# Loads of the adjacency and U3 on ScalarE's queue, a one-pass normalisation, and a first aggregate and U3 product by batch, in a three-step gated graph network on eight cores

**Trace summary.** One profiled execution on the slowest core, in us unless ns is written; L12 is line 12 of the kernel. 1 busy time (PEld: TensorE's weight loads), 2 busy tenths in 40 slices (PEclk: granted clock), 3 DMA queues, 4 the chain that ended last, 5 costly groups with the idle time before them and its releaser, 6 DMA issues.

```text
span 124.2 us, 1884 instructions; the slowest of 8 cores (120.2 to 124.2 us)
## 1 busy us (share of the span) xinstructions
PE 111.6 (90%) x570; PEld 94.4 (76%) x570; DVE 85.1 (69%) x155; ACT 60.3 (49%) x99; POOL 13.5 (11%) x20
## 2 busy tenths in 40 slices
PE   4916999999999999999999999999999995999920
PEld 3706988888988788987888878889788894789910
DVE  0379669998898609897159885099880399680991
ACT  4039285595575465158281653652663623192220
POOL 4040250300000000000000000000000540000740
PEclk9998599999999999999999999999999999999995
DMA  2598800000004510023700226200236000244044
GB/s 66 135 331 251 305 15 0 0 3 5 0 18 151 106 63 5 0 84 87 167 0 3 84 84 128 46 0 0 87 105 147 5 0 3 84 120 134 5 170 168
DMA packets 10475, 9.82 MB, mean 79 GB/s; under 512 B 865, under 2 KB 9313, under 8 KB 10466
## 3 DMA queue, kind: packets, MB, share of 16 engines
q1 hardware_dynamic: 10466, 9.71, 27.3%
HBM read 6.04 MB, written 3.67 MB: 78 GB/s over the span
## 4 chain that ended last, share of the span: by engine, by line
PE 82%; DMA 4%; DVE 3%; issue 3%; POOL 2%; POOLq 1%; ACT 1%; SPq 1%; DVEq 0%; ACTq 0%
PE ps_r L327 14%; PE ps_r L328 13%; PE ps_r L329 13%; PE ps_h L329 8%; PE ps_h L327 8%; PE ps_h L328 8%; PE ps_a L327 5%; PE ps_a L329 5%; PE ps_a L328 5%; DMA x_in<-dram_x 4%; PE ps_t L367 2%; POOLq L50 1%; POOL kept L320 1%; DVE zh L848 1%; PE ps_t L486 1%
## 5 line engine op out<-in xcount | busy, mean ns | idle before, releaser
L327 PE MATMUL ps_r<-a_hi,mat_hi 128*128 128x512 f32 x48 | 19.1, 398 | 1.5 <-DVE a_lo L702 1.5
L328 PE MATMUL ps_r<-a_lo,mat_hi 128*128 128x512 f32 x48 | 19.0, 397 | 0.0
L329 PE MATMUL ps_r<-a_hi,mat_lo 128*128 128x512 f32 x48 | 19.0, 396 | 0.0
L753 DVE TENSOR_TENSOR nat_lo<-moved,nat_hi 128x512 fp32r<-128x512 f32 x8 | 6.7, 884 | 17.7 <-ACT nat_hi L583 17.7
L541 ACT ACTIVATE a_hi<-ps_a 128x512 fp32r<-128x512 f32 x12 | 7.2, 599 | 18.1 <-PE ps_a L329 17.9
L327 PE MATMUL ps_a<-mat_hi,nat_hi 128*128 128x256 f32 x48 | 14.4, 301 | 0.0
L329 PE MATMUL ps_a<-mat_hi,nat_lo 128*128 128x256 f32 x48 | 14.1, 293 | 0.0
L328 PE MATMUL ps_a<-mat_lo,nat_hi 128*128 128x256 f32 x48 | 14.1, 293 | 0.0
L563 ACT ACTIVATE z<-ps_r,bias_z 128x512 f32<-128x512 f32 x12 | 8.3, 689 | 11.8 <-PE ps_r L329 11.8
L549 ACT ACTIVATE r<-ps_r,bias_r 128x512 f32<-128x512 f32 x12 | 8.2, 690 | 10.0 <-PE ps_r L329 8.3
L327 PEld LDWEIGHTS ps_r<-a_hi,mat_hi 128*128 128x128 f32 x48 | 9.0, 188 | 4.1 <-issue 1.9
(11 more groups left out here) (112 smaller groups left out, 241.3 us busy)
## 6 DMA issues: line engine op xcount, KB each, us to landing
bounce<-blocks SPq DMA_DIRECT2D x10, 256.0 KB, 2.6
moved<-bounce SPq DMA_DIRECT2D x20, 128.0 KB, 3.4
w_nat<-dram_w SPq DMA_DIRECT2D x3, 512.0 KB, 8.9
u_nat<-dram_u SPq DMA_DIRECT2D x2, 256.0 KB, 7.9
x_in<-dram_x SPq DMA_DIRECT2D x1, 512.0 KB, 10.0
dram_out<-y_out SPq DMA_DIRECT2D x1, 512.0 KB, 3.0
dram_out<-y_out SPq DMA_DIRECT2D x4, 128.0 KB, 2.0
x_in<-dram_x SPq DMA_DIRECT2D x2, 128.0 KB, 2.5
```

The costliest lines, as they stand in the source:

```text
L327: pe.matmul(dst, st_hi, mv_hi, start=first, stop=False, skip_group_check=True)
L328: pe.matmul(dst, st_hi, mv_lo, start=False, stop=False, skip_group_check=True)
L329: return pe.matmul(dst, st_lo, mv_hi, start=False, stop=last, skip_group_check=True)
L753: nc.vector.tensor_tensor(chunk(nat_lo[q], k), moved_chunk(q, k), chunk(bits(nat_hi[q][:]), k), ALU.subtract).then_inc(nat_split, 1)
```

**Timings so far.**

- time, median of 2 runs: 126.05 us (126.02 to 126.07)
- the profiled execution: its own time, its span: 125.53 us, 124.2 us
- spans of the eight cores: 120.2 to 124.2 us
- busy: TensorE, VectorE, ScalarE, GpSimd: 111.6, 85.1, 60.3, 13.5 us
- the chain that ended last, by engine: PE 82%, DMA 4%, DVE 3%, issue 3%
- longest waits of TensorE: 3.8 us for `normed` (ScalarE, L513), 1.7 us for `ones`, 1.5 us for `a_lo` at the end
- first round of the adjacency on ScalarE, right behind its load: at 8.14 us
- mean granted clock, by core: 0.965 to 0.987

**Reference program.**

```python
h = jnp.maximum(_layernorm(x, axis=-1), 0.0)
for _ in range(3):
    a_in = jnp.einsum('nm,bmd->bnd', adj, h)
    a_out = jnp.einsum('nm,bmd->bnd', adj, h)
    av = jnp.concatenate([a_in, a_out], axis=-1)
    z = sigmoid(_lin(av, w3_w, w3_b) + _lin(h, u3_w, u3_b))
    r = sigmoid(_lin(av, w4_w, w4_b) + _lin(h, u3_w, u3_b))
    hv = tanh(_lin(av, w5_w, w5_b) + _lin(r * h, u5_w, u5_b))
    h = (1.0 - z) * h + z * hv
return x + h
```

**Change tried.** The adjacency and U3 loads are issued by ScalarE, at the head of its list. `centred` goes away: one VectorE pass gives `normed` = (x - mean) * rstd without the clipping, which now goes into the passes that read it (Relu on ScalarE, `max` with 0 on VectorE). The variance of batch 0 no longer stands behind the third load of x. VectorE rounds the first tile, ScalarE the other three. The transposes, the first aggregate and the U3 product go by batch. The sums of the halves of W4 and W5 move from VectorE to GpSimd. The second group is normalised on VectorE alone and rounded on ScalarE. The diff is cut; what is left out are declarations, and the new names of semaphores.

```diff
@@ sync
-            sp.dma_start(adj_nat[:], adj_t).then_inc(loaded["adj"], 16)
-            sp.dma_start(u_nat["u3"][:], weights["u3"]).then_inc(loaded["u3"], 16)
@@ gpsimd
             for b in range(GB):
-                inverse_root(batch(b), b + 1)
-            pool.wait_ge(loaded["w3"], 16)
-            nc.gpsimd.tensor_tensor(w_sum["w3"][:], w_nat["w3"][:, 0:KC], w_nat["w3"][:, KC:2 * KC],
-                                    ALU.add).then_inc(w3_summed, 1)
-            pool.wait_ge(w3_summed, 1)
-
-            pool.wait_ge(w_summed, 1)
+                inverse_root(0, batch(b), b + 1)
+            sum_halves("w4")
+            sum_halves("w5")
+            sum_halves("w3")
+            pool.wait_ge(w_summed["w3"], 1)
             nc.gpsimd.tensor_tensor(w_diff[:], w_sum["w3"][:], w_sum["w4"][:], ALU.subtract).then_inc(w_diff_ready, 1)
-
-            pool.wait_ge(first_split, GB)
-            for b in range(GB):
-                pool.wait_ge(normed_ready[0][b], 1)
-            inverse_root(slice(0, RB), GB + 1)
+            inverse_root(1, slice(0, RB), GB + 1)
@@ tensor
             def turn(q, b):
 
-                for k in range(KC):
-                    for c in range(NCH):
+                for c in range(NCH):
+                    pe.wait_ge(normed_ready[q], b * NCH + c + 1)
+                    for k in range(KC):
                         t = pe.transpose(ps_turned(b)[:, k, c * P:(c + 1) * P],
                                          normed[q][:, b * NCH + c, k * P:(k + 1) * P], ident[:])
                 t.then_inc(turned, 1)
+
+            def first_aggregate(b):
+
+                half = slice(b * N, (b + 1) * N)
+                pe.wait_ge(mat_hi_ready, ADJ + 1)
+                for m in range(NCH):
+                    i = b * NCH + m
+
+                    pe.wait_ge(first_split, i + 1)
+                    for c in range(KC):
+                        cols = slice(c * P, (c + 1) * P)
+
+                        pe.matmul(ps_a[:, c, half], nat_hi[0][:, i, cols], mat_hi[:, ADJ, m, :],
+                                  start=i == 0, stop=False, skip_group_check=True)
+                        pe.matmul(ps_a[:, c, half], nat_lo[0][:, i, cols], mat_hi[:, ADJ, m, :],
+                                  start=False, stop=False, skip_group_check=True)
+                pe.wait_ge(mat_ready, ADJ + 1)
+                for c in range(KC):
+                    for m in range(NCH):
+                        mm = pe.matmul(ps_a[:, c, half], nat_hi[0][:, b * NCH + m, c * P:(c + 1) * P],
+                                       mat_lo[:, ADJ, m, :], start=False, stop=b == GB - 1 and m == NCH - 1,
+                                       skip_group_check=True)
+                    if b == GB - 1:
+                        mm.then_inc(agg_done, 1)
+
+            def first_u3(b):
+
+                half = slice(b * N, (b + 1) * N)
+                pe.wait_ge(hT_split, b + 1)
+                for o in range(KC):
+                    cols = slice(o * P, (o + 1) * P)
+                    for k in range(KC):
+                        triple(ps_r[:, o, half], mat_hi[:, U3, k, cols], mat_lo[:, U3, k, cols],
+                               hT_hi[0][:, k, half], hT_lo[0][:, k, half], b == 0 and k == 0, False)
@@ tensor, start of the list
-            pe.wait_ge(normed_ready[0][0], 1)
             turn(0, 0)
-            pe.wait_ge(mat_ready, ADJ + 1)
-
-            pe.wait_ge(first_split, 1)
-            aggregate(0, 0, 0)
-
-            pe.wait_ge(normed_ready[0][1], 1)
+            first_aggregate(0)
             turn(0, 1)
-            aggregate(0, 1, 0)
-
-            pe.wait_ge(first_split, 2)
-            for c in range(KC):
-                aggregate(0, c, 1).then_inc(agg_done, 1)
             pe.wait_ge(mat_ready, U3 + 1)
-
-            pe.wait_ge(hT_split, KC)
-            for o in range(KC):
-                for k in range(KC):
-                    u3_product(0, o, k)
+            first_u3(0)
+            first_aggregate(1)
+            first_u3(1)
             pe.wait_ge(mat_ready, W4 + 1)
             r_product(0)
@@ scalar
+            act.dma_start(adj_nat[:], adj_t).then_inc(loaded["adj"], 16)
+            act.dma_start(u_nat["u3"][:], weights["u3"]).then_inc(loaded["u3"], 16)
+
             act.wait_ge(neg_half_ready, 1)
             nc.scalar.activation(warm[:], neg_half[:, 0:1], ACT.Sigmoid)
 
 
             round_matrix(ADJ, loaded["adj"], 16)
-            round_first(0)
             round_first(1)
             round_matrix(U3, loaded["u3"], 16)
-            round_turned(0)
+            round_turned(0, (0,))
+            round_first(2)
+            round_first(3)
+            round_turned(0, (1,))
+            round_matrix(W4, w_summed["w4"], 1)
             round_a(0)
-            round_matrix(W4, w_summed, 1)
             copy_turned(0)
...
             make_r(0)
             round_rh(0)
-            normalise_second()
+            round_second()
@@ vector
+            def normalise(q, part, n):
+
+                dve.wait_ge(rstd_ready, n)
+                for i in range(RB)[part]:
+                    nc.vector.tensor_scalar(normed[q][:, i], x_in[q][:, i], mean_var[q][:, i, 0:1],
+                                            rstd[q][:, i:i + 1], ALU.subtract, ALU.mult).then_inc(normed_ready[q], 1)
+
+            def split_first(i):
+
+                if i:
+                    dve.wait_ge(first_hi_ready, i)
+                else:
+                    dve.wait_ge(hi_of_tile_0, 1)
+                nc.vector.scalar_tensor_tensor(out=nat_lo[0][:, i], in0=normed[0][:, i], scalar=0.0,
+                                               in1=bits(nat_hi[0][:, i]), op0=ALU.max,
+                                               op1=ALU.subtract).then_inc(first_split, 1)
@@ vector, start of the list
-            mean_variance(batch(0), 2)
+            mean_variance(0, batch(0), 2)
+            variance_eps(0, batch(0), 1)
             dve.wait_ge(x0_loaded[2], 16)
-            nc.vector.bn_stats(stats[:, NCH, :], x_in[0][:, NCH, :])
-            variance_eps(batch(0), 1)
-            nc.vector.bn_stats(stats[:, NCH + 1, :], x_in[0][:, NCH + 1, :]).then_inc(stats_ready, 1)
-            centre(0, 0)
-            mean_variance(batch(1), 3)
-            centre(0, 1).then_inc(centred_ready, 1)
-            variance_eps(batch(1), 2)
-            centre(0, 2)
-            centre(0, 3).then_inc(centred_ready, 1)
+            statistics(0, batch(1))
+            mean_variance(0, batch(1), 3)
+            variance_eps(0, batch(1), 2)
+            normalise(0, batch(0), 1)
+
+            dve.wait_ge(normed_ready[0], 1)
+            nc.vector.tensor_scalar(nat_hi[0][:, 0], normed[0][:, 0], 0.0, None, ALU.max).then_inc(hi_of_tile_0, 1)
+            split_first(0)
+            split_first(1)
             split_matrix(ADJ)
-            split_first(0)
-            dve.wait_ge(centred_ready, 2)
-            dve.wait_ge(rstd_ready, 2)
-            normalise_last_batch(0)
-            split_first(1)
+            normalise(0, batch(1), 2)
             split_matrix(U3)
-            for b in range(GB):
-                split_turned(0, b)
-            sum_halves("w4")
+            split_turned(0, 0)
+            split_first(2)
+            split_first(3)
+            split_turned(0, 1)
+            split_matrix(W4)
             split_a(0, 0)
-            split_matrix(W4)
             split_a(0, 1)
-            sum_halves("w5")
```

More of the change, by code:

```diff
@@ L108, in gnn_kernel @@
         stats = sb("stats", [P, RB, 6])
[L109 to L113, removed]
+        mean_var = [sb(f"mean_var{q}", [P, RB, 2]) for q in range(GROUPS)]
+        var_eps = [sb(f"var_eps{q}", [P, RB]) for q in range(GROUPS)]
+        rstd = [sb(f"rstd{q}", [P, RB]) for q in range(GROUPS)]
         x_plus_h = sb("x_plus_h", [P, RB, D])
@@ L134, in gnn_kernel @@
         bias_zero = sem("bias_zero")
-        w_summed = sem("w_summed")
-        w3_summed = sem("w3_summed")
+        w_summed = {k: sem(f"{k}_summed") for k in ("w3", "w4", "w5")}
         w_diff_ready = sem("w_diff_ready")
@@ L149, in gnn_kernel @@
         rstd_ready = sem("rstd_ready")
-        centred_ready = sem("centred_ready")
-        neg_mean_rstd_ready = sem("neg_mean_rstd_ready")
-        normed_ready = [[sem(f"normed{q}_batch{b}_ready") for b in range(GB)] for q in range(GROUPS)]
+        normed_ready = [sem(f"normed{q}_ready") for q in range(GROUPS)]
         first_hi_ready = sem("first_hi_ready")
+        hi_of_tile_0 = sem("hi_of_tile_0")
         first_split = sem("first_split")
-        second_centred = sem("second_centred")
         second_hi_ready = sem("second_hi_ready")
+        second_split = sem("second_split")
         turned = sem("turned")
@@ L287, in _, with inverse_root, sum_halves @@
             pool.wait_ge(neg_half_ready, 1)
-            def inverse_root(part, n):
+            def inverse_root(q, part, n):
                 pool.wait_ge(var_ready, n)
```

(113 more changed lines are left out.)

**Effect.** New time over old: 1.0423, so slower.

| | before | changed |
|---|---|---|
| time, median | 126.11 us (10 runs) | 131.62 us (11 runs) |
| ratio to before, 95% interval | | 1.0423 (1.0377 to 1.0469) |
| spans of the eight cores | 120.2 to 124.2 us | 124.4 to 131.4 us |

The changed kernel is slower by 4.2%; the forecast was 124.6 us. Some executions run in a slower state of the chip; the medians count all runs and the ratios only the undisturbed ones, so the two can differ a little. The profiled execution of the changed kernel took 132.97 us, somewhat above the median, so it is read here stage by stage and on all cores, and never by its whole span alone.

What follows compares the result with a forecast made beforehand. TensorE was taken to set the time, with gain only from an earlier W4 product: 1.7 us at full clock or 0.4 at low clock, weighed nearly equally, from 126.11 us to likeliest 124.6 us, range 123.1 to 126.2.

Steps and rivals of the forecast that it cites:

- The GpSimd sums and the second group's passes have slack in front of TensorE and bring nothing.: W4 and W5 sums moved to GpSimd and the second group's normalising passes: slack ahead of TensorE, so no gain.
- With x still landing at 6.99 us.: Kernel start: x lands at 6.99 us, statistics and variances end near 8.3, first transposes near 8.7, 1.8 us earlier.
- the strongest way to a slower kernel: Adjacency and U3 loads on their own queue delay x's third part over 1.5 us; low clock returns; kernel 126.9 us.
- The chain of VectorE passes up to the U3 product: VectorE works without a pause from the statistics through the splits, ending near 12.7 us, where batch 0's U3 product can start.
- 36 matmuls of half width in 4.2 us: TensorE ahead of W4: 36 matmuls of 256 columns, about 4.2 us, so W4 starts near 16.9 us at full clock.
- I weigh the two nearly equally: TensorE before W4: full clock wins 1.7 us; low clock over 2.7 us loses 1.3, leaving 0.4; nearly equal weights.
- That an earlier W4 product would reach the end undiminished.: TensorE hardly stops after 15.8 us, so the change pays only by starting W4, at 18.62 us, earlier.

**Why the prediction was wrong.**

The changed kernel took 131.62 us against 126.11 before (1.0423, 1.0377 to 1.0469); forecast was 124.6, with 123.1 to 126.2 as the range. The main cause of the measured outcome is that the sums of W4 and W5, moved to GpSimd, and VectorE's passes at the start shut each other out, and the moved loads, by landing x later, pushed those passes right onto the sums. With the two sums alone put back on VectorE the kernel took 127.35 us, 4.3 us of the 5.5 lost. With the two loads alone put back it took 127.29, and with both 125.83. Point by point (times of stages are medians over the eight cores of the profiled execution, and the W4 product is the first product with W4, `r_product(0)`):

- **"The GpSimd sums and the second group's passes have slack in front of TensorE and bring nothing."** This step failed, and put at nothing what cost most. The sums' results have slack, but making them cost VectorE its time. In the changed kernel a pair of splits of 128x256 beside the sums takes 2.85 us instead of 0.76 (core 3), and from the first transposes to the first split of the turned tile it takes 6.63 us in the median of the cores; with the sums on VectorE 3.01. That it is the collision of the passes, not the wait for the sums as data, is shown by two GpSimd passes whose result nobody reads, added to the kernel with loads and sums both put back: the same pair took 2.85 us again, and the kernel went from 125.83 to 127.47 us. The Trainium skill, "SBUF — State Buffer", section "Who interferes with whom", says that a VectorE instruction with two SBUF inputs contends with a GpSimd instruction that reads SBUF, that one in a two-port mode contends with GpSimd too, and that whoever issues first holds the shared ports for the whole instruction. The traces agree: a split of 0.42 us that starts just after a sum of 1.27 us lasts 1.44 us, and the split of the turned tile, which reads PSUM, takes 0.68 us beside a sum as it does without one.
- **"With x still landing at 6.99 us."** This step, that x lands as early as before, failed too. The first statistics on the third part of x moved from 6.17 to 8.43 us in the median of the cores, since the adjacency and U3 loads ran at the same time as x. That took all that the earlier variance and the one-pass normalisation brought: from these statistics to the first transposes it takes about 1.9 us instead of 4.2, but the transposes start at 10.30 us, before at 10.32. The kernel before with only the two loads moved took 128.37 us (1.0157, 1.0077 to 1.0236). The prediction had named this delay as the strongest way to a slower kernel, at 126.9 us; the mechanism was real, and by itself it does not make the loss. The Trainium skill, "DMA: Bandwidth & Descriptors", section "Issuing engines are not separate DMA queues", has it that loads issued by several engines interleave on the same 16 DMA engines and save only the time to issue them; by that rule the second queue could only trade x's landing for the adjacency's, and the traces agree (adjacency first used at 4.47 us instead of 8.14 on core 3, x's last part at 9.73 instead of 6.99).
- **The two are not additive.** Loads alone put back: 127.29 us. Sums alone put back: 127.35. Both: 125.83. Each by itself costs about 1.5 us over that, together 5.8 (by the ratios the moved loads alone cost 2.3 us and both together 6.5; the 127.29 has no ratio, as its runs spread from 124.60 to 131.92). With the loads on the second queue W4 stands earlier on SyncE's list and has landed when GpSimd comes free, so the first sum starts 0.1 us ahead of the first split on every core, and on six of the eight a second one follows at once. With the loads put back GpSimd has to wait for W4, and fewer passes meet the sums: one core of eight ended at 126.0 us, the others at 120.2 to 122.2.
- **The chain of VectorE passes up to the U3 product in 5.7 us from the landing of x, and 36 matmuls of half width in 4.2 us.** Right, where neither cause disturbs it. With loads and sums put back, the core whose x landed at 7.50 us started the U3 product at 13.23 and the W4 product at 17.73, so the two took 5.7 and 4.5 us.
- **"I weigh the two nearly equally"**, full or half clock. With both put back the granted clock was 1.00 on all cores from 6.7 to 25.5 us. In the changed kernel it averaged 0.51 over the cores from 11.6 to 15 us, 0.56 to 18.7 and 0.67 to 22.5, and from the first split of the turned tile to the W4 product it took 7.00 us in the median, not 5.33. Those 1.7 us, mostly low clock, come with the two causes above: with the sums alone put back this stretch took 6.42 us, and with both put back and the two scratch passes added 6.24. Ten more warm-up matmuls in the changed kernel filled TensorE's pause, kept the clock full up to the transposes and raised its average from 11.6 to 15 us from 0.51 to 0.80, but this stretch took 6.85 us and the kernel 132.07. What brings the low clock stays open. Of the forecast itself: 1.7 us won at full clock and 0.4 at half, weighed equally, give 125.0 us and not 124.6, which leans to the full clock.
- **That an earlier W4 product would reach the end undiminished.** With both put back it started 2.0 us earlier in the median, and the kernel won 0.9%, 1.1 us; some 1.2 us were lost again behind it, where TensorE catches up with VectorE: its waits there add up to 1.1 us in the median of the cores, before to 0.0. In the changed kernel itself this plays no part: from the W4 product to the end it takes 104.6 us, before 104.2.

In sum, by medians over the cores, from the kernel with both put back to the changed one the W4 product starts 7.3 us later: 2.5 up to the first transposes by the late landing of x, 3.6 in the passes that wait for the sums, 1.7 mostly by the low clock that follows (stage medians need not add up exactly). These are shares and not the loss itself: the two profiled executions took 124.40 and 132.97 us, further apart than the medians, 125.83 and 131.62.

**What to carry to other kernels.**

Before you move an elementwise pass from VectorE to GpSimd, look at where in time it will lie, and not at how idle GpSimd is. Here the splits and the normalisation, whose inputs are in SBUF, waited for it, and the passes that read PSUM and the statistics did not; so place it beside such passes. A load moved to a second queue can delay what was first in the old one, as x here by about 2 us, so put there only what may land at the cost of the rest. Two such moves must be tried one at a time: here each alone cost about 1.5 us and both together 5.8.

**What the runs showed of the hardware that was not expected.**

- The wait is of whole instructions. Two splits beside two 128x512 sums on GpSimd took 2.85 us in both kernels that had them so, one with real sums and one with scratch passes, against 0.76 free; the GpSimd pass suffers as well (1.54 us for `w_diff` on core 3 of the changed kernel, 1.30 before). It was also seen on the normalisation, a pass with one SBUF tile and two columns of scalars: a pair took 1.68 to 2.87 us beside sums, 0.73 free.
- VectorE passes that read PSUM are not held up: in the kernel with both put back, two passes of `a_lo` took 1.29 us for the pair while GpSimd made `w_diff`, as anywhere else (core 2, first two lines). Nor are the statistics, which read one tile in SBUF: in the kernel with the loads alone put back, three of them took 1.07 us beside `w_diff` (core 0, last two lines), and 1.06 us free on core 3 of the kernel before.

```profile
16.46 1.49 POOL L301 TENSOR_TENSOR w_diff<-w_sum 128x512 f32<-128x512 f32 x1 [0.20 <-POOL w_sum L293]
16.89 1.29 DVE L700 TENSOR_TENSOR a_lo<-ps_a,a_hi 128x512 fp32r<-128x512 f32 x2
...
15.96 1.30 POOL L302 TENSOR_TENSOR w_diff<-w_sum 128x512 f32<-128x512 f32 x1
16.47 1.07 DVE L643 BATCH_NORM_STATS2 stats<-x_in 128x6 f32<-128x256 f32 x3
```

- TensorE's clock can be full up to the first transposes and fall to 0.56 and 0.50 right behind them, with TensorE busy for 1.93 of 3.40 us and 2.73 of 3.70 us (core 3 with ten more warm-ups). It can also stay at 1.00 through such work: on core 5 of the same execution with 1.78 of 3.40 us and 2.91 of 3.70, and with both put back on core 2 with 1.89 of 4.90 us followed by 2.71 of 3.40.
